# Expert numbers of half blocks held in registers, and four buffers for their turned rows

## The diff under test

Before, each engine (TensorE, ScalarE, VectorE) loads a block's expert number when it comes to that block (VectorE one block earlier, for the gates). After, at step 4 of the full blocks 20 to 40 each of them loads the number of the half that comes 21 blocks later, and keeps it. The halves' turned rows get four buffers, each half of an `xT` buffer, with semaphores of their own; SyncE issues the transfer of a half two places earlier in its order, with the wait on `up_done` moved by two blocks.

```diff
 
         x2blk = cut(512).rearrange("p (t n) -> p t n", t=TB)
         xT = [cut(512).bitcast(F16).rearrange("p (l k n) -> p l k n", k=DK, l=2) for _ in range(2)]
-        xT_half = [x.rearrange("p l k n -> p (l k n)")[:, 0:512].rearrange("p (l k n) -> p l k n", k=DK, l=2) for x in xT]
+        xT_half = [xT[(FULL + m) % 2].rearrange("p l k n -> p (l k n)")[:, m // 2 * 512:m // 2 * 512 + 512]
+                   .rearrange("p (l k n) -> p l k n", k=DK, l=2) for m in range(4)]
         g32 = [cut(256) for _ in range(2)]
         gs = [cut(256).bitcast(F16).rearrange("p (l n) -> p l n", l=2) for _ in range(4)]
         ybuf = [cut(512).rearrange("p (t n) -> p t n", t=TB) for _ in range(2)]
...
                      "logits_done top_step below_set w1_hi w2_hi w1_lo w2_lo "
                      "route_step route_iota exp_gate counts_done picked_ready routed rows_sent "
                      "up_done gelu_done g_hi g_ready down_done y_read y_ready "
-                     "meta_taken carried meta_loaded xT_loaded0 xT_loaded1 x2blk_loaded b2_loaded "
+                     "meta_taken carried meta_loaded xT_loaded0 xT_loaded1 xh_loaded0 xh_loaded1 xh_loaded2 xh_loaded3 x2blk_loaded b2_loaded "
                      "y_stored0 y_stored1 y_added y_part").split():
             s[name] = sem(name)
 
...
 
         FIRST_HALF = NSH + FULL
         LAG_FULL, LAG_HALF = 2, 6
+
+        def fetches(G):
+
+            return FIRST_HALF - HALF <= G < FIRST_HALF
 
         def is_last(G):
             return isinstance(G, int) and G == NBLK - 1
...
             def load_xT(n):
 
                 if n >= 2:
-                    sp.wait_ge(s["up_done"], FC * (n + (NSH - 1)))
-                dst = xT[n % 2] if n < FULL else xT_half[n % 2]
-                sp.dma_start_transpose(dst.rearrange("p l k n -> p (l k) n"),
-                                       rows16_dram[rows_of(n), :]).then_inc(s[f"xT_loaded{n % 2}"], 16)
+                    sp.wait_ge(s["up_done"], FC * (NSH + n - (1 if n < FULL + 2 else 3)))
+                if n < FULL:
+                    sp.dma_start_transpose(xT[n % 2].rearrange("p l k n -> p (l k) n"),
+                                           rows16_dram[rows_of(n), :]).then_inc(s[f"xT_loaded{n % 2}"], 16)
+                else:
+                    m = (n - FULL) % 4
+                    sp.dma_start_transpose(xT_half[m].rearrange("p l k n -> p (l k) n"),
+                                           rows16_dram[rows_of(n), :]).then_inc(s[f"xh_loaded{m}"], 16)
 
             def expert_of(n):
                 return sp.value_load(blk_expert[0:1, ds(n, 1)], min_val=0, max_val=E - 1)
...
             finish_shared(NSH - 1, (NSH - 1) % 2)
             load_rows(2)
             for n in range(NRT - 2):
-                load_xT(n + 2)
+                if n < FULL:
+                    load_xT(n + 2)
+                if FULL + 2 <= n + 4 < NRT:
+                    load_xT(n + 4)
                 load_b2(n + (1 + NSH), expert_of(n + 1))
                 if n + 3 < NRT:
                     load_rows(n + 3)
...
                 act.wait_ge(s[loaded], (HALVES - 2 * E + half + 1) * 16)
                 act.activation(w[:, half * 2048:half * 2048 + 1024], stage, ACT.Copy, scale=W_SCALE).then_inc(s[done], 1)
 
+            bias_expert = {}
+
             def body(G, parity, routed, before, at_start=False, slot=0, prior=None, nth=None):
+                def expert_of(n):
+                    return act.value_load(blk_expert[0:1, ds(n, 1)], min_val=0, max_val=E - 1)
+
                 e = E
                 if routed:
-                    e = act.value_load(blk_expert[0:1, ds(G - NSH, 1)], min_val=0, max_val=E - 1)
+                    e = bias_expert[G] if G in bias_expert else expert_of(G - NSH)
                 for f in range(FC):
+                    if f == 4 and fetches(G):
+                        bias_expert[G + HALF] = expert_of(G + HALF - NSH)
                     got(act, "up_done", FC * G + f)
                     c = FC * G + f
                     at = slice(0, width(G))
...
                 if chunk == 1:
                     op.then_inc(s[done], 1)
 
+            gate_expert = {}
+
             def body(G, parity, routed, before, at_start=False, slot=-1, prior=None, nth=None):
+                def expert_of(n):
+                    return dve.value_load(blk_expert[0:1, ds(n, 1)], min_val=0, max_val=E - 1)
+
                 for f in range(FC):
+                    if f == 4 and fetches(G):
+                        gate_expert[G + HALF] = expert_of(G + HALF - NSH)
                     c = FC * G + f
                     if G < FIRST_HALF:
                         got(dve, "gelu_done", c)
...
                     if f == (6 if G < FIRST_HALF else 7) and next_kind(G, routed) == "routed":
 
                         n = G + (1 - NSH)
-                        expert = dve.value_load(blk_expert[0:1, ds(n, 1)], min_val=0, max_val=E - 1)
+                        expert = gate_expert[NSH + n] if NSH + n in gate_expert else expert_of(n)
                         dve.wait_ge(s["meta_loaded"], 16 * (n + 1))
                         if not (isinstance(n, int) and n < SLOTS):
 
...
                         x_hi, x_lo = (store[:, G, :, l, k, :] for l in range(2))
                     else:
                         out_f = hid[f % 4][:, 0:width(G)]
-                        x_hi, x_lo = ((xT if G < FIRST_HALF else xT_half)[parity][:, l, k, :] for l in range(2))
+                        x = xT[parity] if G < FIRST_HALF else xT_half[(G - FIRST_HALF) % 4]
+                        x_hi, x_lo = (x[:, l, k, :] for l in range(2))
                     pe.matmul(out_f, w_hi, x_hi, start=k == 0, stop=False)
                     pe.matmul(out_f, w_hi, x_lo, start=False, stop=False)
                     op = pe.matmul(out_f, w_lo, x_hi, start=False, stop=k == DK - 1)
...
                 if isinstance(G, int) and G == NSH:
                     pe.wait_ge(s["routed"], 1)
                     pe.wait_ge(s["w1_lo"], HALVES)
-                e = expert_of(G - NSH) if routed else E
+                e = E
+                if routed:
+                    e = experts[G] if G in experts else expert_of(G - NSH)
                 experts[G] = e
                 lag = LAG_FULL if G < FIRST_HALF else LAG_HALF
                 for f in range(FC):
-                    if f == 0 and routed:
+                    if f == 0 and G >= FIRST_HALF:
+                        m = G - FIRST_HALF
+                        pe.wait_ge(s[f"xh_loaded{m % 4}"], 16 * (m // 4 + 1))
+                    elif f == 0 and routed:
                         pe.wait_ge(s[f"xT_loaded{parity}"], 16 * nth)
                     if f == 2 and isinstance(G, int) and G == NSH:
                         pe.wait_ge(s["w2_lo"], HALVES)
+                    if f == 4 and fetches(G):
+                        experts[G + HALF] = expert_of(G + HALF - NSH)
                     up(G, parity, e, f)
                     d = FC * G + f - lag
                     if d >= 0 and not (G == FIRST_HALF and f < LAG_HALF - LAG_FULL):
```

## The program it belongs to

```python
topk_p, topk_i = jax.lax.top_k(jax.nn.softmax(xf @ Wr, axis=-1), 2)
topk_p = topk_p / jnp.sum(topk_p, axis=-1, keepdims=True)
gate = zeros((N, 8)).at[arange(N)[:, None], topk_i].add(topk_p)
for e in range(8):
    h = new_gelu(xf @ Wfc[e] + bfc[e]) @ Wproj[e] + bproj[e]
    routed = routed + h * gate[:, e:e + 1]
```

## Where the time went without the edit

| | before |
|---|---|
| median of 3 runs | 830.58 us |
| the profiled execution | 826.5 us, span 824.8 us |
| TensorE matmul busy | 759.3 us (92%) |
| VectorE / ScalarE busy | 616.8 us / 385.2 us |
| full blocks, 630 to 680 us: TensorE, VectorE, ScalarE busy | 50.00, 34.67, 18.03 of 50 us |
| halves, 780 to 800 us: TensorE, VectorE, ScalarE busy | 18.14, 13.08, 9.32 of 20 us |
| mean granted TensorE clock | 0.965 |

### Its profile

The page is one execution under the profiler, slowest core; times in us unless marked ns, Lnnn a source line. Parts: engine busy times, 40 slices in busy tenths (PEclk is TensorE's granted clock), DMA queues, the critical chain, the costliest instruction groups (busy, mean ns, idle before and its releaser), DMA issues.

```text
span 824.8 us, 21882 instructions
## 1 busy us (share of the span) xinstructions
PE 759.3 (92%) x6919; PEld 625.3 (76%) x6919; DVE 616.8 (75%) x1870; ACT 385.2 (47%) x865; POOL 229.3 (28%) x221
## 2 busy tenths in 40 slices
PE   3999999999649899999999999999999999898895
PEld 1677777777428788888888888888888897666663
DVE  4589999998569998888876667666666666566664
ACT  5657666775224455555533333333333334444442
POOL 3210111011100026666403333333333333222332
PEclk9899999999559999999999999999999999999998
DMA  6557788754333457888734444443444433332341
GB/s 201 145 150 170 194 202 186 179 121 86 82 108 108 140 172 247 238 251 252 234 91 66 67 66 61 67 63 63 65 67 66 66 57 61 61 57 54 61 66 27
DMA packets 163123, 97.29 MB, mean 118 GB/s; under 512 B 105260, under 2 KB 158408, under 8 KB 163016
## 3 DMA queue, kind: packets, MB, share of 16 engines
q1 hardware_dynamic: 149720, 78.81, 38.7%
q0 software_dynamic: 13296, 17.09, 11.9%
HBM read 38.73 MB, written 36.15 MB: 91 GB/s over the span
## 4 chain that ended last, share of the span: by engine, by line
PE 77%; DVE 8%; DMA 7%; issue 3%; ACT 2%; SPq 2%; POOL 0%; ACTq 0%; DVEq 0%
PE bank_kv L1334 8%; PE bank_kv L1335 8%; PE bank_kv L1336 8%; PE bank_st L1311 5%; PE bank_st L1313 5%; PE bank_st L1312 5%; PE bank L1313 5%; PE bank L1311 5%; PE bank L1312 5%; PE bank_kv L1233 4%; DMA expert_buffers<-rows_by_expert 4%; PE bank_st L1218 4%; PE bank_kv L1327 3%; PE bank_st L1186 3%; PE bank L1240 2%
## 5 line engine op out<-in xcount | busy, mean ns | idle before, releaser
L752 ACT ACTIVATE expert_buffers<-bank_st,bias_columns 128x256 f32<-128x256 f32 (+1 forms) x248 | 108.3, 438 | 169.8 <-PE bank_st L1313 121.8
L1334 PE MATMUL bank_kv<-w_parts,expert_buffers 128*128 (+1 forms) x656 | 179.3, 273 | 3.3 <-DVE expert_buffers L1106 3.1
L1335 PE MATMUL bank_kv<-w_parts,expert_buffers 128*128 (+1 forms) x656 | 179.1, 273 | 0.0
L1336 PE MATMUL bank_kv<-w_parts,expert_buffers 128*128 (+1 forms) x656 | 179.1, 273 | 0.0
L752 ACT ACTIVATE expert_buffers<-bank,bias_columns 128x256 f32<-128x256 f32 (+1 forms) x248 | 108.5, 438 | 144.5 <-PE bank L1313 77.7
L1105 DVE TENSOR_SCALAR expert_buffers<-expert_buffers 128x256 f16<-128x256 f32 x328 | 102.4, 312 | 76.2 <-ACT expert_buffers L752 75.5
L1106 DVE SCALAR_TENSOR_TENSOR expert_buffers<-expert_buffers 128x256 f16<-128x256 f32 x328 | 139.6, 426 | 11.3
L601 POOL DMA_INDIRECT out<-expert_buffers,token x71 | 119.1, 1677 | 15.1 <-issue 14.8
L1311 PE MATMUL bank_st<-expert_buffers,w_parts 128*128 128x256 f16 (+1 forms) x368 | 88.6, 250 | 14.2 <-DMA expert_buffers<-rows_by_expert 9.7
L582 POOL DMA_INDIRECT rows_by_expert<-rows,dest_rows x64 | 67.0, 1046 | 99.8 <-ACT expert_buffers L752 92.2
L1313 PE MATMUL bank_st<-expert_buffers,w_parts 128*128 128x256 f16 (+1 forms) x368 | 88.5, 249 | 0.0
(11 more groups left out here) (198 smaller groups left out, 1556.8 us busy)
## 6 DMA issues: line engine op xcount, KB each, us to landing
rows_by_expert<-w_parts SPq DMA_DIRECT2D x12, 795.0 KB, 5.1
stage_w<-in_L_ffn_Wfc SPq DMA_DIRECT2D x16, 512.0 KB, 4.0
stage_w<-in_L_ffn_Wproj SPq DMA_DIRECT2D x16, 512.0 KB, 4.8
expert_buffers<-in_L_ffn_bproj SPq DMA_DIRECT2D x46, 128.0 KB, 2.9
rows<-in_x SPq DMA_DIRECT2D x16, 256.0 KB, 4.8
x_residual<-rows SPq DMA_DIRECT2D x16, 256.0 KB, 2.5
expert_buffers<-x_residual SPq DMA_DIRECT2D x16, 256.0 KB, 3.0
out<-expert_buffers SPq DMA_DIRECT2D x16, 256.0 KB, 3.7
```

What stands on the lines that cost most here:

```text
L752: act.activation(spare[:, at], hid[c % 4][:, 0:width(G)], ACT.Gelu_apprx_tanh, bias=bias, scale=UNSCALE).then_inc(s["gelu_done"], 1)
L1334: pe.matmul(y, g[:, 0, tile(t)], w_hi, start=f == 0 and t == 0, stop=False, skip_group_check=True)
L1335: pe.matmul(y, g[:, 0, tile(t)], w_lo, start=False, stop=False, skip_group_check=True)
L1336: op = pe.matmul(y, g[:, 1, tile(t)], w_hi, start=False, stop=f == FC - 1, skip_group_check=True)
```

## Forecast, written ahead of the run

The prediction took TensorE to set the pace in the 21 half blocks: 830.6 - 20.7 us of seam loss + 5 us kept at the seams, about 815 us, range 809 to 822; faster by over 1% 0.88.

## On the chip

Run time went down by 2.3%.

The kernel after takes 811.48 us (median of 4 runs, 811.3 to 812.28) against 830.08 us before (828.4 to 834.15): the ratio is 0.9766, with a 95% interval of 0.9735 to 0.9797. That is 18.6 us less, inside the forecast range.

What follows compares the result with a forecast made beforehand.

Steps and rivals of the forecast that it cites:

- two things that fill the seams: Between halves: waits for turned rows and TensorE's expert-number load, within 1.15 us lost per half; slower matmuls fill the rest.
- TensorE's own load of the expert number: At the seams between halves: 0.302 + 0.151 us on TensorE's queue, removed by holding the numbers in registers.
- the wait for the turned rows: First matmul of six halves waits 8.6 us in all; the transfer starts only after the half before has ended.
- a wait for ScalarE's Gelu: Waits booked on ScalarE, 4.5 us in 12 halves, read as TensorE's own load because that Gelu isn't the one needed.
- The second load in the full blocks: In full blocks, TensorE busy 50.00 of 50.00 us despite one load per block; a second priced at nothing.
- the strongest way to a slower time: Second load in 21 full blocks isn't hidden, stalls TensorE about 1 us each, ends about 836 us; no separate chance given.
- the 0.25 us per seam: Kept at 20 seams, 5 us in all, for register arithmetic and VectorE's smaller slack behind its block write-out.
- the 20.7 us between the third and the last half: Time at seams: 18 halves of 6.43 us against 5.28 us of steps, 1.15 us each, taken as removable.

Runs made afterwards that it cites:

- The numbers alone: The kernel after with the two buffers and transfer order of before, only the expert numbers loaded early: 824.75 us, ratio 0.9903.
- the buffers alone: The kernel after without the three early loads, so four buffers and earlier transfers with numbers loaded at the half: 826.7 us, ratio 0.9946.
- The four partly changed kernels: Numbers early, two buffers: 824.75 us; four buffers, numbers at the half: 826.7; four buffers, TensorE's numbers early: 813.21; numbers early, two buffers, transpose before gates: 817.24.
- the five changed kernels: The kernel with the whole change, 811.48 us, and the four with only part of it or another transfer order, 813.21 to 826.7 us.

## Afterwards

### Why the prediction was right

The kernel became faster because almost nothing stops TensorE any more at the seams between the half blocks (the 21 last routed blocks, of 128 rows; halves below). What had stopped it there was its own load of the expert number and, at six seams, rows that came late. From one second product to the next, the 20 steps that cross a seam took 33.0 us before and 13.9 us after, where 20 steps inside a half take 13.2 us. The whole stretch of the halves, from the first to the last weight load of their second product, fell from 131.1 us (130.7 in a second profile of the same kernel) to 110.6 us. The rest of the gain fits a stretch at a lower clock that is gone, in which three steps took 1.65 us longer.

- The prediction named two things that fill the seams, TensorE's own load of the expert number and the wait for the turned rows. Both were right, and neither is the main one by itself. In the trace of the kernel before, the six seams with a wait for rows hold 10.7 us beyond the steps, the other fourteen 9.1 us.
- TensorE's own load: with the four buffers but every number still loaded at the half, the halves take 124.2 us and the kernel 826.7 us; with TensorE's numbers alone in registers on top, 110.9 us and 813.21 us. That is 13.3 us over 20 seams, 0.67 us each, more than the 0.302 + 0.151 us that the load itself shows in the trace: with every number still loaded at the half the first weight load of a half came about 0.7 us late (15.0 us of idle booked on "issue" at 21 places).
- The profile books part of that idle time as a wait for ScalarE's Gelu. The prediction read it as TensorE's own load, and that held: with ScalarE and VectorE loading their numbers at the half again, the kernel took 813.21 us, and TensorE waited for neither at a seam.
- The wait for the turned rows: right that it had to go, but its reason was only half of it. The prediction said that the transfer starts only after the half before has ended. In the trace of the kernel before it starts 2.27 us after the seam (seam 749.76, issue 752.03 us), because in SyncE's order it stands behind the load of the gates, which waits for VectorE's copy. With the numbers early and two buffers, the halves took 123.2 us; with the transpose then moved ahead of the gates, 113.8 us. The record of the issue tells little of this: it is 1.24 us long, and the rows land 3.4 us after its start (2.7 to 5.2). The Trainium skill, Perfetto Trace Analysis, section "DMA Instruction — HWDGE (DVE, Sync)", says that the profile's span of such an instruction doesn't hold the movement of the data; the trace agrees.
- The two parts need each other, which the prediction didn't say. The numbers alone take the halves down by 7.9 us (to 123.2), the buffers alone by 6.9 us (to 124.2), both together by 20.5 us. Whichever of the two waits is left covers most of what the other one cost: with the numbers alone 12 halves waited for rows, where 6 had.
- The second load in the full blocks (256 rows) costs nothing, as priced: from the first routed number to the halves 268.4 us before and 267.8 us after, and from 445 to 679 us no two matmuls of TensorE start more than 0.12 us apart, before or after. So the strongest way to a slower time did not come. The trace fits a queue that is ahead there, since matmuls start 0.11 us apart in full blocks and 0.055 us apart in halves; this reason was argued, not tested.
- The step that was mis-sized is the 0.25 us per seam, 5 us in all, that the sum kept for register arithmetic and for VectorE's burst of writing out a block: the seams kept 0.7 us in all (13.9 against 13.2). ScalarE did wait for VectorE, 3.2 us in 7 places between 660 and 800 us, but TensorE did not; its one wait of 0.4 us for VectorE stands at the last product of the last half, before and after alike. So the halves gained 20.5 us where 15.7 were forecast.
- The sum counted the 20.7 us between the third and the last half, which is 18 seams, as the loss of all 20. The first two seams held another 1.65 us; about 1.1 us of small delays inside the halves stayed. That these nearly cancel is luck.
- The whole time gained 18.6 us, 1.9 us less than the halves; the full 20.5 us would have given 809.6 us, at the edge of the range. The four partly changed kernels show the same: against 830.58 us they gained 2.1 to 4.0 us less than their halves. The stage ahead of the routed blocks ended at 415.3 and 420.9 us in the two profiles of the kernel before, and at 421.6 to 423.6 us in the five changed kernels. It varies between executions; whether the changed kernels also lose 2 or 3 us there is left open.

### What to carry to other kernels

When two waits end at the same seam, the price of each read from the trace is not what its removal brings: here 7.9 and 6.9 us apart and 20.5 us together. Before taking away the one that ends last, look where the next one would end, down to the place of its transfer in the issuing engine's order. The load of a run-time number into a register cost nothing in the full blocks of this kernel and 0.67 us at each seam between its halves, where the steps are shorter; moving it to the former paid. No run put the load inside a half, away from the seam, so it isn't shown whether the short steps or the seam makes it dear.

### What the runs showed of the hardware

- Loading one number from SBUF takes TensorE's queue 0.302 us, with 0.151 us of register operations behind it. With the rows in time it cost 0.67 us at each seam between halves (124.2 against 110.9 us over 20 seams). In full blocks the same load at the seam left no two matmul starts more than 0.12 us apart.
- After the longest wait for rows in the kernel before (1.91 us, until 717.26 us) the granted clock was 0.76 on average between 717 and 724 us. From about 718.5 to 722.1 us the matmuls started 0.107 us apart in place of 0.055, half the pace, as at the lower level of 1.2 GHz. Three steps then took 1.09, 1.28 and 1.26 us in place of 0.66, so the wait cost about 1.65 us beyond itself. In the second profile of that kernel, after a wait of 2.0 us, the stretch from 723 to 730 us shows 0.76 again. With two buffers and the transpose ahead of the gates a wait of 1.7 us was followed by a granted clock of 1.00 (770 to 782 us) and no weight load longer than 98 ns.

The windows of the kernel before and of its second profile (us, busy TensorE, weight loads, VectorE, ScalarE, GpSimd, then granted clock, DMA share, GB/s):

```profile
711.00:717.00 6.00, 4.35 (x51) 3.20 (x48) 4.16 (x13) 2.58 (x7) 1.86 (x3) 1.00 0.47 70
717.00:724.00 7.00, 6.74 (x61) 5.21 (x62) 2.02 (x9) 2.46 (x7) 1.44 (x1) 0.76 0.27 50
```

```profile
723.00:730.00 7.00, 6.63 (x60) 4.96 (x61) 1.95 (x8) 2.40 (x7) 1.35 (x1) 0.76 0.30 49
```
